# Unit tables, row loads and a bias table reordered in a routed feed-forward kernel

### Which function is being tuned?

```python
def _L0_xattn_ref(x, w1, v1, w2):            # w1 = v1 = w2 = ctx, 8 x 722 x 512
    x1 = jnp.einsum('eth,efh->etf', x, w1)
    x2 = jnp.einsum('eth,efh->etf', x, v1)
    h = jax.nn.gelu(x1, approximate=True) * x2
    return jnp.einsum('etf,efh->eth', h, w2)

def _L0_ffn_ref(h, router_w, w1, b1, w2, b2):   # 16 experts, 512 -> 1024 -> 512
    b, s, d = h.shape
    x = h.reshape(-1, d)
    logits = x @ router_w
    assign = jnp.argmax(logits, axis=-1)
    w = jax.nn.sigmoid(jnp.take_along_axis(logits, assign[:, None], axis=1)[:, 0])
    hh = jnp.einsum('nd,edf->nef', x, w1) + b1
    hh = jax.nn.gelu(hh, approximate=False)
    all_out = jnp.einsum('nef,efd->ned', hh, w2) + b2
    out = jnp.take_along_axis(all_out, assign[:, None, None], axis=1)[:, 0, :]
    return (out * w[:, None]).reshape(b, s, d)

x = x + _L0_xattn_ref(_layernorm(x, axis=-1), ctx, ctx, ctx)      # x: 8 x 100 x 512
x = x + _L0_ffn_ref(_layernorm(x, axis=-1), router_w, w1, b1, w2, b2)
```

### What was edited?

The unit tables' matmuls come ahead of TensorE's third first layer, and the VectorE steps `plan` and `unit_tables` are moved up with them. GpSimd issues its row loads before the outputs of the first units. `b2` is copied in DRAM into an array that is laid out by quarter of the model width; it is then loaded in one transfer of 128 pieces of 6 KB instead of four transfers with 1,536 pieces of 512 bytes, and it stands after all the row loads.

```diff
--- before.py
+++ after.py
@@ -101,6 +101,8 @@
 def build(nc, x, ctx_main, ctx_rest, ctxT_a, ctxT_b, router, w1, b1, w2, b2, consts, out):
     rows = nc.dram_tensor("rows", (E * CAP, ROW), F32).ap()
     out_q = out.rearrange("b t (q d) -> (b t q) d", q=Q)
+
+    b2_rows = nc.dram_tensor("b2_rows", (Q, E - SLOTS, DQ), F32).ap()
 
     with ExitStack() as stack:
         def sb(name, shape, dt=F32):
@@ -192,7 +194,8 @@
         s_ctxT = [sems(f"s_ctxT{i}_", 2) for i in range(2)]
         s_x, s_ctx = sems("s_x_in", 3), sems("s_ctx", 2)
         s_w1, s_w2 = ([sems(f"{n}_{i}_", 2) for i in range(SLOTS)] for n in ("s_w1", "s_w2"))
-        s_b2, s_b2_rest, s_row = sem("s_b2"), sem("s_b2_rest"), sems("s_row", RB)
+        s_b2, s_b2_rows, s_b2_rest = sem("s_b2"), sem("s_b2_rows"), sem("s_b2_rest")
+        s_row = sems("s_row", RB)
 
         s_first, s_extra, s_ahead, s_more = sems("s_first", 3), sems("s_extra", 2), sem("s_ahead"), sem("s_more")
 
@@ -265,6 +268,7 @@
             load_ctxT(1, 1)
             load_ctx(1)
             load_x(2)
+            sp.dma_start(b2_rows, b2[SLOTS:].rearrange("e (q d) -> q e d", q=Q)).then_inc(s_b2_rows, 16)
             for b in range(NB):
                 if b + 2 < NB:
                     for part in range(2):
@@ -293,16 +297,15 @@
             load_weights(4 * SLOTS - sum(EARLY))
             sp.wait_ge(s_pad[1], 16)
             load_first(SLOTS, 2 * SLOTS, 0, s_first[1])
-
-            sp.wait_ge(s_x2, NB)
-            sp.wait_ge(s_xnps, NB)
-            for q in range(Q):
-                sp.dma_start(b2s[U * q:U * q + U, SLOTS:, :],
-                             b2[SLOTS:, DQ * q:DQ * q + DQ].unsqueeze(0).to_broadcast([U, E - SLOTS, DQ])
-                             ).then_inc(s_b2_rest, 16)
             for i in range(2, PADS):
                 sp.wait_ge(s_pad[i], 16)
             load_first(2 * SLOTS, E, 0, s_first[2])
+
+            sp.wait_ge(s_x2, NB)
+            sp.wait_ge(s_xnps, NB)
+            sp.wait_ge(s_b2_rows, 16)
+            sp.dma_start(b2s[:, SLOTS:, :], b2_rows.unsqueeze(1).to_broadcast([Q, U, E - SLOTS, DQ])
+                         .rearrange("q t e d -> q t (e d)")).then_inc(s_b2_rest, 16)
 
 
             sp.wait_ge(s_plan, 1)
@@ -443,13 +446,13 @@
             first_layer(1, 1, 16)
             transpose_tokens(2)
             second_layer(0, 0, 16)
-            first_layer(2, 2, 16)
             pe.wait_ge(s_tab, 16)
             pe.wait_ge(s_pos, NB)
             nc.tensor.matmul(p_rk[0:1, 0:MAXU], unit_f[:, 0:1], ident[0:MAXU, 0:MAXU], start=True, stop=False)
             nc.tensor.matmul(p_rk[0:1, 0:MAXU], unit_f[:, 1:2], packing, start=False, stop=True)
             nc.tensor.matmul(p_rk[0:1, 64:64 + EXTRA], unit_f[:, 2:3], picked[:, :], start=True, stop=True
                              ).then_inc(s_eofps, 1)
+            first_layer(2, 2, 16)
             transpose_tokens(3)
             second_layer(1, 1, 16)
             first_layer(3, 3, 16)
@@ -768,6 +771,7 @@
             place(NB - 1)
             pads()
             units_of()
+            plan()
             hidden_units(1)
             tokens(2)
             hidden_bias(1, slice(1, 2))
@@ -775,11 +779,10 @@
             dve.wait_ge(s_b2v, 1)
             residual_bias(slice(0, 1), head_of(0))
             finish(0, head_of(0))
+            unit_tables()
             dve.wait_ge(s_pre[3], 16)
             next_tokens(3, head_of(3))
-            plan()
             hidden_units(2)
-            unit_tables()
             tokens(3)
             hidden_bias(2, slice(2, 3))
             residual_bias(slice(1, 2), head_of(1))
@@ -813,7 +816,7 @@
             dve.wait_ge(s_ahead, 16 * (AHEAD - 2))
             dve.wait_ge(s_first[1], 16 * Q)
             unit(SLOTS + 1, e5, before5, mine5, after5)
-            dve.wait_ge(s_b2_rest, 16 * Q)
+            dve.wait_ge(s_b2_rest, 16)
             with dve.Fori(SLOTS + 2, SLOTS + AHEAD - 1) as j:
                 unit(j, *unit_of(j))
             more_loads = dve.value_load(counts[0:1, 1:2], min_val=1, max_val=EXTRA - AHEAD)
@@ -917,7 +920,6 @@
                                              y_out[:, r, :], None, bounds_check=last_out, oob_is_err=False
                                              ).then_inc(done, 16)
 
-            scatter_unit(0, 0, s_head_done)
             for i in range(RB):
                 pool.wait_ge(s_row[i], 16 * len(range(i, NB, RB)))
                 apart()
@@ -927,15 +929,16 @@
             pool.wait_ge(s_eof, 2)
             for k in range(2):
                 load_extra(pool, k, s_extra[k])
-            scatter_unit(1, 1, s_head_done)
             for k in range(2, AHEAD):
                 load_extra(pool, k, s_ahead)
-            scatter_unit(2, 2, s_head_done)
-            scatter_unit(3, 3, s_head_done)
+            scatter_unit(0, 0, s_head_done)
+            scatter_unit(1, 1, s_head_done)
             more_loads = pool.value_load(counts[0:1, 1:2], min_val=1, max_val=EXTRA - AHEAD)
             with pool.Fori(AHEAD, more_loads + AHEAD) as k:
                 load_extra(pool, k, s_more)
             pairs = pool.snap((pool.value_load(counts[0:1, 0:1], min_val=E, max_val=E + EXTRA) + 1) // 2)
+            for j in range(2, SLOTS):
+                scatter_unit(j, j, s_head_done)
             for r in range(2):
                 scatter_unit(SLOTS + r, SLOTS + r, s_done[r])
             with pool.Fori(1, pairs) as i:
```

### What does the profiler show before the change?

How to read it: one execution, slowest core, us unless ns; L and a number is a source line. 1 busy time by engine, 2 the same in 40 slices (tenths; PEclk the granted TensorE clock), 3 DMA queues, 4 the chain that set the end, 5 groups by cost and what they waited for, 6 DMA issues and landing times.

```text
span 289.7 us, 9809 instructions
## 1 busy us (share of the span) xinstructions
PE 239.9 (83%) x3767; PEld 171.6 (59%) x3768; DVE 120.7 (42%) x425; ACT 32.4 (11%) x76; POOL 74.2 (26%) x99
## 2 busy tenths in 40 slices
PE   0899999999999999985854699799799697788950
PEld 0769587685867846563542467566567465465640
DVE  3034354453444336743330345545446363354430
ACT  0410111201112013000100001101011010010100
POOL 2402032130321603663441111221212211212130
PEclk9999999999999998699976899999999999999996
DMA  6999899999999999899999998899999999999910
GB/s 227 378 386 364 291 315 382 369 369 390 344 417 389 372 340 427 301 318 191 220 265 346 377 420 359 309 355 421 421 425 422 425 422 419 422 425 418 422 66 8
DMA packets 22148, 100.93 MB, mean 348 GB/s; under 512 B 4098, under 2 KB 7814, under 8 KB 12912
## 3 DMA queue, kind: packets, MB, share of 16 engines
q1 hardware_dynamic: 18336, 94.35, 86.7%
q0 software_dynamic: 3648, 6.03, 6.8%
q10 hardware_dynamic: 144, 0.27, 0.3%
HBM read 95.93 MB, written 5.14 MB: 349 GB/s over the span
## 4 chain that ended last, share of the span: by engine, by line
PE 66%; DMA 14%; issue 9%; SPq 3%; POOL 2%; DVE 2%; POOLq 1%; DVEq 0%
PE bank L340 15%; PE bank L347 15%; PE bank L420 15%; PE bank L409 14%; DMA W<-in_w 9%; DMA area<-rows 3%; SPq L249 2%; PE bank L428 2%; PE bank L355 2%; PE bank L325 1%; DMA xs<-in_x 1%; DMA rows<-area,pad_at 1%; PE bank L331 1%; POOL rows L908 1%; POOLq L229 1%
## 5 line engine op out<-in xcount | busy, mean ns | idle before, releaser
L409 PE MATMUL bank<-W,area 128*32 128x256 f32 x1024 | 66.9, 397 | 26.4 <-issue 17.5
L420 PE MATMUL bank<-W,area 128*32 128x128 f32 x2048 | 65.5, 281 | 1.7 <-DVE area L748 1.3
L409 PEld LDWEIGHTS bank<-W,area 128*32 128x32 f32 x1024 | 34.4, 113 | 48.7 <-issue 27.7
L420 PEld LDWEIGHTS bank<-W,area 128*32 128x32 f32 x2048 | 56.4, 113 | 6.5 <-issue 1.7
L916 POOL DMA_INDIRECT out<-area,out_at x32 | 31.4, 981 | 111.7 <-DVE area L748 108.5
L340 PEld LDWEIGHTS bank<-xnT,area 128*128 128x128 f32 (+1 forms) x384 | 44.7, 194 | 4.7 <-issue 4.6
L347 PE MATMUL bank<-area,hidT 128*100 128x512 f32 (+1 forms) x96 | 46.8, 601 | 0.0
L340 PE MATMUL bank<-xnT,area 128*128 128x100 f32 (+1 forms) x384 | 45.2, 280 | 1.3 <-issue 1.3
L724 DVE STREAM_TRANSPOSE area<-bank 128x256 f32<-128x256 f32 x32 | 14.4, 450 | 62.7 <-PE bank L409 56.7
L516 ACT ACTIVATE area<-area 128x256 f32<-128x256 f32 x32 | 13.3, 416 | 149.3 <-PE bank L420 141.2
L866 POOL DMA_INDIRECT rows<-row,pos x8 | 8.6, 1070 | 49.1 <-DVE pos L594 41.5
(11 more groups left out here) (110 smaller groups left out, 149.8 us busy)
## 6 DMA issues: line engine op xcount, KB each, us to landing
W<-in_w SPq DMA_DIRECT2D x64, 1024.0 KB, 17.1
area<-in_ctx_main SPq DMA_DIRECT2D x8, 1280.0 KB
area<-in_ctxT_a SPq DMA_DIRECT2D x8, 768.0 KB, 8.1
area<-in_ctxT_b SPq DMA_DIRECT2D x8, 676.0 KB, 7.3
xs<-in_x SPq DMA_DIRECT2D x8, 200.0 KB
area<-in_ctx_rest SPq DMA_DIRECT2D x8, 160.0 KB
area<-rows POOLq DMA_DIRECT2D x12, 66.0 KB, 8.5
xs<-in_b SPq DMA_DIRECT2D x4, 192.0 KB
```

The costliest lines, as they stand in the source:

```text
L409: last = nc.tensor.matmul(p_h[U * q:U * q + U, 0:FQ], curT[:, U * k:U * k + U], mine, start=(k == 0), stop=(k == KD - 1), tile_position=(0 ...
L420: last = nc.tensor.matmul(p_y[U * q:U * q + U, 0:DQ], hT[:, U * c:U * c + U], W2[:, slot, c, DQ * q:DQ * q + DQ], start=(c == 0), stop=(c ...
```

### How fast was the old version?

| what | value |
|---|---|
| median of 3 runs | 293.18 us (292.08 to 296.49) |
| profiled execution, its time | 291.33 us |
| profiled execution, its span | 289.7 us |
| TensorE matmul busy | 239.9 us (83%) |
| VectorE busy | 120.7 us (42%) |
| GpSimd busy | 74.2 us (26%) |
| DMA moved, mean rate | 100.93 MB, 348 GB/s |
| DMA packets, under 2 KB of them | 22148, 7814 |

### What did the forecast say?

It took the bound to be a chain of row loads, TensorE idle and streaming weights behind busy DMA engines. Three overlapping gains, not added, were taken as 5.4 us: 293.18 - 5.4 = 287.8 us, likely 283 to 292 us.

### Did it help?

New time over old: 1.0124, so slower.

| | kernel before | changed kernel |
|---|---|---|
| median of 10 runs | 293.32 us (292.08 to 296.75) | 298.23 us (294.47 to 300.22) |
| ratio | | 1.0124 (95% interval 1.0075 to 1.0174) |
| span of the profiled execution | 289.7 us | 295.1 us |

The change made the kernel slower, by 1.2%; the ratio compares the fast runs of both kernels alone, and as four of the changed kernel's ten runs were slow ones, the medians of all runs lie 1.7% apart. First, lines of the changed kernel's page: the span, the rate in each of the 40 slices, and the packets.

What follows compares the result with a forecast made beforehand.

Steps and rivals of the forecast that it cites:

- fewer small pieces save 2 to 3 us of the DMA engines: DMA engines, about 120 to 155 us: removing most of the 1,536 pieces of 512 bytes was estimated to save 2 to 3 us.
- SyncE's queue holds the weights back by 4.4 us: SyncE, before the first streaming weight at 139.98 us: dropping three of four b2 issues frees some 4.4 us of its queue.
- GpSimd's row loads begin 3 to 4 us sooner: GpSimd, the 8.90 us row load from 132.53: earlier tables and no outputs ahead should start that wait 3 to 4 us sooner.
- 5.37 us of TensorE idle at 150.52 is part of the path that the loads set: TensorE at 150.52 us: its 5.37 us idle was read as a chain link between GpSimd's row load and the weight transfer.
- the three gains: Shorter SyncE queue (4.4 us), fewer DMA pieces (2 to 3 us), earlier GpSimd row loads (3 to 4 us); overlapping, not additive.
- The way to a slower time that was named: Outputs behind GpSimd's loads free buffers late; VectorE, then TensorE wait, weight slots release later: about 296 us; slower given 0.06.

### Why was the prediction wrong?

The forecast was 287.8 us, 5.4 us faster; measured were 298.23 us against 293.32 us, 1.2% slower (interval of the ratio 1.0075 to 1.0174).

**The main cause.** The changed kernel loads the rest of b2 in one transfer whose outermost dimension is the four quarters. It had at most four of its 128 pieces in flight and took 25.68 us from issue to landing at 158.50 us; VectorE idled 13.26 us for it ahead of the seventh unit's transpose, and TensorE's eighth unit of 32 tokens began at 160.21 us, 4.3 us later than before. With the same pieces loaded in four transfers, each with 32 tokens outermost, and nothing else altered, the pieces were through at 145.3 us, the eighth unit began at 154.84 us and the kernel took 292.55 us, 0.9989 of the kernel before (0.9953 to 1.0025). The b2 part put alone into the kernel before gave 1.013 (1.004 to 1.022), though in its one trace a late row load and a branch of TensorE's (told below), and not the wait for b2, held TensorE up. With eight rows outermost, still in one transfer, eight pieces were in flight, b2 landed at 151.95 us, and the ratio was 1.0025 (0.9984 to 1.0066); with two outermost, two were in flight, b2 landed at 171.83 us, and the ratio was 1.0478 (1.0393 to 1.0563). So the outermost size, not the number of transfers or the size of the pieces, sets how wide b2 is carried, and the width decides whether it lands in time. The streaming weights are not the way by which it costs: the first of them, issued behind b2, landed at 162.4 us instead of 151.2, but from the eighth unit's start to the last weight transfer of the chain TensorE waited 3.5 us for weights, and 2.6 us before.

The Trainium skill has a rule for this in "DMA: Bandwidth & Descriptors", under "Why a DMA increments its semaphore by 16 and not by 1": a transfer runs on the largest number of engines, up to 16, that divides the slowest dimension (of size over 1) of both sides. By that rule the changed kernel's transfer has four engines, and the runs agree: 2, 4 and 8 pieces in flight with 2, 4 and 8 outermost, and 13 to 15 with 32.

**Step "fewer small pieces save 2 to 3 us of the DMA engines".** This is the step that failed worst. It counted only pieces, took the 128 large ones as spread over all engines, and put the wait for their landing at nothing, where VectorE then waited 13.26 us. The DMA busy share could not warn of it: in 145 to 155 us it reads 1.01 in the changed kernel at 194 GB/s. Of this 1.01, b2's pieces are 0.24 and the 8 KB pieces of the weights 0.70, the latter at 646 ns each in the median against 418 before in the same stretch. And even spread wide the larger pieces bought nothing: with the new orders, 1,536 pieces of 512 bytes gave 0.9981 (0.9939 to 1.0023) and 128 of 6 KB gave 0.9989 (0.9953 to 1.0025).

**Step "SyncE's queue holds the weights back by 4.4 us".** It was said that a stream of weights that starts earlier should end earlier. Half right and worth nothing. The queue was freed at 133.4 us, yet the first streaming weight left at 143.67 us (139.98 before). It waits for the last first layer of the first expert, the sixth unit's. The waits of SyncE's queue between 134 and 143 us, in the kernel with b2 in four transfers:

```profile
SPq L252 <- PE bank L414: 5.9, 1, 5.9
```

SyncE stood ready 5.9 us for TensorE. In the kernel before, SyncE waited 0.4 us there: queue and TensorE came ready almost together, so taking one away left the other. Nor does the stream's start set the end: with eight rows outermost the first streaming weight left at 143.86 us, 3.9 us later than before, and the time was the same (1.0025).

**Step "GpSimd's row loads begin 3 to 4 us sooner".** They did not. GpSimd's timeline, first the kernel before, then the changed kernel:

```profile
125.89 0.79 POOL L230 DMA_DIRECT2D area<-rows  x1 [1.84 <-issue]
```

```profile
126.48 0.79 POOL L233 DMA_DIRECT2D area<-rows  x1 [4.31 <-issue]
```

The first row load went at 126.48 us instead of 125.89, and the one whose 8.90 us were to begin 3 to 4 us sooner at 132.50 instead of 132.53. What GpSimd waits for there is the landing of its own pad scatters, the last of which was issued at 121.09 and 121.20 us and is waited for right ahead of the tables: it landed at 124.18 and 124.77 us, and the first row load followed 1.71 us later in both kernels. Tables made sooner only turn 1.84 us of idle time into 4.31. In the changed kernel TensorE idled 5.42 us for the tokens of that load.

**Step "5.37 us of TensorE idle at 150.52 is part of the path that the loads set".** Misread. VectorE had long delivered, and nothing of the change is waited for: TensorE's sequencer shows one branch of the loop over the units, 5.84 us long from 149.01 us. It stands at the same place in every kernel run here, 5.2 to 8.0 us long, and the eighth unit begins 1.0 to 1.1 us after its end in the five kernels in which b2 landed by 153.30 us: a wait of 6.53 us for b2 cost nothing measurable. In the changed kernel the unit began 3.0 us after the branch's end, with two outermost 17.8 us: there it is b2 that TensorE waits for. That the branch waits for its code is inferred, not tested: in all seven traces one instruction packet of 16 KB starts inside it, in the kernel before at 151.3 us. The Trainium skill, "Runtime: NRT & Kernel Launch", under "Instruction fetch mechanics", tells that a taken branch out of the loaded pages stalls until the page is fetched; this fits. In the changed kernel the branch took 7.96 us and ended 2.4 us later than before, so that of the 4.3 us by which the eighth unit is late in this trace about 2 us are the wait for b2 alone. Whether the narrow transfer also held the branch up stays open; with two outermost, narrower still, the branch took 5.68 us.

**What was right.** Time lost or won on the units' path around 150 us does reach the end: the eighth unit began 4.3 us later than before, and the span grew by 5.4 us; from the eighth unit's start to the end of the span it is 133.4 to 135.6 us in all seven traces. That the time would lie within 2% was given a chance of 0.49 and came, but as small gains, not as a loss. The 5.4 us itself is a choice: no sum of the three gains leads to it.

**The way to a slower time that was named** (outputs behind the loads, buffers free late, 296 us) was not it: with all the new orders and b2 spread wide, no time was lost (0.9989 and 0.9981).

### What carries over to other kernels?

Before merging transfers, look at the outermost dimension of both sides, broadcasts included: a merged transfer with 4 outermost is narrower than four with 32, however large its pieces. A busy share of the DMA engines near 1 doesn't say that the transfer you wait for has them; count its pieces in flight, or its time from issue to landing. And before counting on an idle gap of TensorE, find out what ends it: here a branch of TensorE's own, 5.2 us or longer in every kernel, in which a late load can hide.

### What did the runs show of the hardware that was not expected?

One branch in TensorE's loop took 5.84 us in the kernel before and 5.24 to 7.96 us in the others, while other passes through the same branch took 0.07 to 0.33 us. After such a gap the first layer took 3.64 us, against 1.93 us later; the granted clock of 155 to 165 us, behind 10.15 us of idle TensorE, was 0.52 in the changed kernel (0.68 before, behind 5.37 us): the lower of the two levels, 1.2 GHz, for nearly all of that stretch (about two thirds of it before). And a 6 KB piece took about as long whatever the width, 397 to 519 ns in the median with 2 to 13 in flight: a narrow transfer does not make up for it by faster pieces.
